# A gated cross-attention layer with a ternary FFN on one core: the order of the prologue and the dealing of PSUM banks are changed

**Trace summary.** The page is one execution under the profiler, slowest core; times in us unless marked ns, Lnnn a source line. Parts: engine busy times, 40 slices in busy tenths (PEclk is TensorE's granted clock), DMA queues, the critical chain, the costliest instruction groups (busy, mean ns, idle before and its releaser), DMA issues.

```text
span 478.2 us, 7997 instructions
## 1 busy us (share of the span) xinstructions
PE 434.2 (91%) x2934; PEld 265.4 (55%) x2934; DVE 285.4 (60%) x577; ACT 261.7 (55%) x584; POOL 155.7 (33%) x145
## 2 busy tenths in 40 slices
PE   0676989999898989899999999999998999999996
PEld 0355565757575756576656665455543456655553
DVE  2586676677868898864223843879896584122111
ACT  3464667777657777867367883677676540000000
POOL 1202011020238787851000002488658760000000
PEclk9996999999999999899999999999998999999999
DMA  7960286888419878579659733449987984100111
GB/s 226 297 258 2 86 287 248 286 293 320 155 45 365 301 244 325 183 242 374 227 192 336 237 116 133 151 145 251 225 208 213 259 136 91 56 35 34 41 49 37
DMA packets 51751, 92.18 MB, mean 193 GB/s; under 512 B 29664, under 2 KB 31712, under 8 KB 51584
## 3 DMA queue, kind: packets, MB, share of 16 engines
q1 hardware_dynamic: 51712, 91.67, 60.2%
HBM read 81.82 MB, written 3.28 MB: 178 GB/s over the span
## 4 chain that ended last, share of the span: by engine, by line
PE 59%; DVE 18%; ACT 7%; DMA 5%; issue 5%; POOL 4%; SPq 1%; ACTq 0%; POOLq 0%; DVEq 0%
PE pair L1187 23%; PE pair L1391 18%; PE pair L1219 5%; PE pair L1354 4%; DMA region_c<-ctx_t 3%; PE bank L1269 2%; DVE region_w L833 2%; ACT region_q L665 2%; DVE h_part L1066 2%; DVE wm L808 2%; POOL region_i L519 2%; ACT region_aw L734 2%; POOL region_i L539 2%; DMA region_aw<-region_c 2%; DVE region_w L901 1%
## 5 line engine op out<-in xcount | busy, mean ns | idle before, releaser
L1354 PE MATMUL pair<-region_w,region_q 128*128 128x512 fp8e4 (+1 forms) x448 | 89.7, 384 | 1.3 <-ACT region_aw L734 1.1
L519 POOL TENSOR_SCALAR region_i<-stage,wtot 128x1024 int16<-128x1024 f32 x64 | 74.4, 1172 | 47.4 <-DVE region_w L901 26.2
L1187 PE MATMUL pair<-region_x,region_w 128*128 128x400 f16 x384 | 71.8, 342 | 7.0 <-ACT region_h L614 4.6
L555 POOL TENSOR_TENSOR region_q<-region_q,srcp 100x400 f32<-100x400 f32 x32 | 38.2, 1194 | 110.1 <-DVE srcp L963 110.1
L1187 PE MATMUL pair<-region_aw 128*128 128x400 f16 x384 | 66.8, 333 | 0.0
L1354 PEld LDWEIGHTS pair<-region_w,region_q 128*128 128x128 bf16 (+1 forms) x448 | 39.3, 99 | 48.3 <-issue 2.6
L1187 PEld LDWEIGHTS pair<-region_x,region_w 128*128 128x128 f16 x384 | 37.0, 100 | 38.1 <-ACT region_h L614 8.3
L1187 PEld LDWEIGHTS pair<-region_aw 128*128 128x128 f16 x384 | 37.2, 98 | 26.3
L633 ACT ACTIVATE region_i<-stage 128x1024 bf16<-128x1024 f32 x45 | 47.7, 1060 | 4.7 <-DMA stage<-w 2.8
L1155 DVE TENSOR_TENSOR region_q<-pair,region_q 128x384 f32<-128x384 f32 (+1 forms) x16 | 9.2, 574 | 60.3 <-PE pair L1391 58.2
L1391 PE MATMUL pair<-region_aw,region_w 128*128 128x416 bf16 x256 | 45.2, 339 | 0.0
(11 more groups left out here) (158 smaller groups left out, 648.4 us busy)
## 6 DMA issues: line engine op xcount, KB each, us to landing
stage<-w SPq DMA_DIRECT2D x120, 512.0 KB, 4.7
region_w<-wq SPq DMA_DIRECT2D x8, 512.0 KB, 4.5
region_w<-wout SPq DMA_DIRECT2D x8, 512.0 KB, 5.5
region_w<-x_tok SPq DMA_DIRECT2D x8, 400.0 KB
region_x<-x_t SPq DMA_DIRECT2D x4, 800.0 KB, 6.9
region_w<-wkv SPq DMA_DIRECT2D x8, 256.0 KB, 4.5
out_t<-region_q SPq DMA_DIRECT2D x8, 208.0 KB, 1.9
out_t<-region_q SPq DMA_DIRECT2D x8, 192.0 KB, 1.9
```

Source lines behind the costliest of these rows:

```text
L519: nc.gpsimd.tensor_scalar(wint[:, int_slot(t), :], stage_tile(n), wtot[:, p // 2, 2:3], 0.0, ALU.mult, ALU.add).then_inc(w_int, 1)
L555: nc.gpsimd.tensor_tensor(sm[:, g % NSM], sm[:, g % NSM], srcp[:, g % 2, :].to_broadcast([S, HB, S]), ALU.mult).then_inc(normed, 1)
L1187: last = nc.tensor.matmul(out, wk[a], xk[b], start=(k == first and n == 0), stop=(k == final and n == 2))
L1354: last = nc.tensor.matmul(out[g * REST:g * REST + w, :], x, w1_q[:, j:j + 4, kk, :], start=(kk == 0), stop=(kk == KC - 1))
```

**Timings so far.**

| | before |
|---|---|
| median of 3 runs | 477.29 us (476.95 to 480.47) |
| profiled execution, its own time | 479.97 us |
| its span | 478.2 us |
| TensorE busy (PE) | 434.2 us, 91% |
| VectorE (DVE) / ScalarE (ACT) / GpSimd (POOL) busy | 285.4 / 261.7 / 155.7 us |
| chain that ended last | PE 59%, DVE 18%, ACT 7%, DMA 5%, issue 5% |
| HBM | 178 GB/s over the span |

**Computes.**

```python
# x [8,100,1024], ctx [8,722,256] (the causal mask leaves its first 100 rows), 16 heads of 64
q = layernorm(x) @ Wq.T
k, v = split(ctx @ Wkv.T)
p = softmax(causal(q @ k.T / 8))
x = x + tanh(g_attn) * ((p @ v) @ Wout.T)
# bitlinear: activations rounded to int8 by token, weights to -1, 0, 1 by mean(|w|)
x = x + tanh(g_ffn) * bitlinear(gelu(bitlinear(layernorm(x), w1)), w2)
```

**Change tried.**

- The context and the K/V weights of blocks 0 and 1 are loaded first. Each sequence of x comes as one transfer of 96 rows, and the last four rows of four sequences together; Wv's magnitudes are loaded after the first weight tiles.
- K and V of block 1 are projected in the prologue, with those of block 0, ahead of the transposes of x; ScalarE copies all four V units there.
- LN1's statistics: ScalarE takes sequences 0, 2 and 4, VectorE the other five. The second half's statistics and norm now stand ahead of the low parts in VectorE's order.
- The 16 transposes are called one by one; the last four stand between the first parts of a Q product.
- Banks: the three banks go to units in the order in which they begin, not in the order in which they end.
- In the slots, VectorE takes the minima of both heads of a pair at the even slot. An M product that stands ahead of a Q part is put after the first two k of that part.
- The context's magnitude is taken at the start of the kernel; the weights' part of it and MAX_V come one slot later.

```diff
-        slot_units = {-2: [(0, "K", 0), (0, "K", 1), (0, "M", 0), (0, "V", 0), (0, "V", 1)],
+        slot_units = {-2: [(0, "K", 0), (0, "K", 1), (0, "V", 0), (0, "V", 1), (1, "K", 0), (1, "K", 1),
+                           (1, "V", 0), (1, "V", 1), (0, "M", 0)],
...
-            slot_units[s] = [(c, "K", 0), (c, "K", 1)]
+            slot_units[s] = [(c, "K", 0), (c, "K", 1)] if c > 1 else []
...
-            slot_units[s + 3] = [(c, "V", 0), (c, "V", 1)]
+            slot_units[s + 3] = [(c, "V", 0), (c, "V", 1)] if c > 1 else []
...
-        slot_units[2] = [MAX_V] + slot_units[2]
+        slot_units[3] = [MAX_V] + slot_units[3]
...
+        begun = []
+        for s in sorted(slot_units):
+            begun += sorted((u for u in slot_units[s] if u not in begun), key=lambda u: (u[1] != "M" or s < 0, NUMBER[u]))
+            begun += [u for (at, u), ks in part_of_q.items() if at == s and u not in begun]
+        BANK = {u: n % 3 for n, u in enumerate(begun)}
+        LAST_IN = dict(zip(begun[3:], begun))
...
+        EVEN = S // 16 * 16
+        SUMMED = [0, 2, 4]
...
+            def load_x(half):
+
+                bs = slice(half * HB, (half + 1) * HB)
+                sp.dma_start(x_rows[EVEN:S, bs, :], x_tok[bs, EVEN:S, :].rearrange("b t f -> t b f"))\
+                    .then_inc(x_rest_in[half], 16)
+                for b in range(half * HB, (half + 1) * HB):
+                    sp.dma_start(x_rows[0:EVEN, b, :], x_tok[b, 0:EVEN, :]).then_inc(x_in[b], 16)
...
-            for b in range(4):
-                sp.dma_start(x_rows[:, b, :], x_tok[b]).then_inc(x_in[b], 16)
+            sp.dma_start(ctx_sb[:], ctx_t).then_inc(ctx_in, 16)
+            load_wkv(0)
+            load_wkv(1)
+            load_x(0)
             load_wq(0)
-            load_wkv(0)
-            sp.dma_start(ctx_sb[:], ctx_t).then_inc(ctx_in, 16)
-            for b in range(4, B):
-                sp.dma_start(x_rows[:, b, :], x_tok[b]).then_inc(x_in[b], 16)
+            load_x(1)
             load_wq(1)
-            load_wkv(1)
-            sp.dma_start(wv_all, wv).then_inc(wv_in, 16)
...
# ScalarE
-            ln1_sums(1)
-            ln1_sums(3)
-            ln1_root(0)
             copy_unit(0, "K", 0)
             copy_unit(0, "K", 1)
-            ln1_sums(5)
-            for m in range(4):
+            ln1_sums(0)
+            copy_v(0, 0)
+            ln1_sums(2)
+            copy_v(0, 1)
+            ln1_root(0)
+            copy_unit(1, "K", 0)
+            copy_unit(1, "K", 1)
+            ln1_sums(4)
+            copy_v(1, 0)
+            copy_v(1, 1)
+            for m in range(3):
                 copy_xn(m)
+            ln1_root(1)
             split_hi(0)
-            for m in range(4, KC):
+            for m in range(3, 2 * KC):
                 copy_xn(m)
-            ln1_sums(7)
-            ln1_root(1)
             copy_unit(0, "Q", 0)
-            for m in range(KC, 2 * KC):
-                copy_xn(m)
             split_hi(1)
             copy_unit(0, "Q", 1)
...
# VectorE
-            ln1_stats(0)
-            ln1_stats(2)
+            ctx_magnitude()
+            ln1_stats(1)
+            ln1_stats(3)
+            ln1_norm(0)
             dve.wait_ge(consts_made, 4)
             largest(0)
-            ln1_norm(0)
-            ln1_stats(4)
+            ln1_stats(5)
+            ln1_stats(6)
             scale(0)
-            for m in range(3):
-                xn_low(m)
-            ln1_stats(6)
-            for m in range(3, KC):
+            ln1_stats(7)
+            ln1_norm(1)
+            for m in range(4):
                 xn_low(m)
             split_lo(0)
-            copy_v(0, 0)
-            copy_v(0, 1)
-            ln1_norm(1)
+            for m in range(4, 2 * KC):
+                xn_low(m)
             largest(1)
-            for m in range(KC, 2 * KC):
-                xn_low(m)
             scale(1)
             split_lo(1)
...
-                dve.wait_ge(scores_done, s + 1)
-                nc.vector.tensor_reduce(least[:, s % 2, :],
-                                        bank[3 + s % 2][0:S, 0:HALF].rearrange("p (b k) -> p b k", b=HB),
-                                        AX.X, ALU.min).then_inc(min_done, 1)
+                for g in (s, s + 1) if s % 2 == 0 else ():
+                    dve.wait_ge(scores_done, g + 1)
+                    nc.vector.tensor_reduce(least[:, g % 2, :],
+                                            bank[3 + g % 2][0:S, 0:HALF].rearrange("p (b k) -> p b k", b=HB),
+                                            AX.X, ALU.min).then_inc(min_done, 1)
...
# TensorE
-            project(0, "K", 0)
-            project(0, "K", 1)
-            project(0, "M", 0)
-            turn_x(0)
-            project(0, "V", 0)
-            project(0, "V", 1)
-            project(0, "Q", 0)
-            turn_x(1)
+            for unit in slot_units[-2]:
+                project(*unit)
+            for m in range(KC + 4):
+                turn_x(m)
+            for n in range(4):
+                project(0, "Q", 0, range(n, n + 1))
+                turn_x(KC + 4 + n)
+            project(0, "Q", 0, range(4, KC))
+            project(0, "Q", 1, range(4))
             project(1, "M", 0)
-            project(0, "Q", 1)
+            project(0, "Q", 1, range(4, KC))
             for s in range(NGROUP + 3):
                 if s < NGROUP and s % 2 == 0:
                     scores(s // 2)
+                held = []
                 for unit in slot_units.get(s, []):
-                    project(*unit, part_of_q.get((s, unit), range(KC)))
+                    ks = part_of_q.get((s, unit), range(KC))
+                    if unit[1] == "M" and unit is not slot_units[s][-1] \
+                            and slot_units[s][slot_units[s].index(unit) + 1][1] == "Q":
+                        held.append(unit)
+                    elif held:
+                        project(*unit, ks[:2])
+                        project(*held.pop())
+                        project(*unit, ks[2:])
+                    else:
+                        project(*unit, ks)
```

More of the change, by code:

```diff
@@ L159, in flamingo_layer @@
         x_in = [sem(f"x_in{b}") for b in range(B)]
+        x_rest_in = [sem(f"x_rest_in{half}") for half in range(2)]
         ctx_in, g_in = (sem(n) for n in ("ctx_in", "g_in"))
@@ L211, in flamingo_layer @@
         slot_units[4 * (KC - 1) - 2] = slot_units.pop(4 * (KC - 1) - 3)
-        slot_units[2] = [MAX_V] + slot_units[2]
+        slot_units[3] = [MAX_V] + slot_units[3]
         for s, job in job_slot.items():
-            slot_units[s + 1] = [(job, "M", 0)] + slot_units.get(s + 1, [])
+            units = slot_units.get(s + 1, [])
+            lead = [u for u in units[:1] if u[1] == "K"]
+            slot_units[s + 1] = lead + [(job, "M", 0)] + units[len(lead):]
         part_of_q = {}
@@ L242, in flamingo_layer, with x_loaded @@
         AT = {job: n for n, job in enumerate(ORDER)}
+        EVEN = S // 16 * 16
+        SUMMED = [0, 2, 4]
+        OWN = [slice(1, HB, 2), slice(HB + 1, B)]
+        NSUMMED = [2, 3]
+        def x_loaded(e, b):
+            e.wait_ge(x_in[b], 16)
+            e.wait_ge(x_rest_in[b // HB], 16)
         def job_data(job):
@@ L452, in _ @@
                 load_tile(n)
+            sp.dma_start(wv_all, wv).then_inc(wv_in, 16)
             load_wq(2)
@@ L577, in ln1_sums @@
             def ln1_sums(b):
-                act.wait_ge(x_in[b], 16)
-                if b > 1:
-                    act.wait_ge(ln1_act, b // 2)
+                n = SUMMED.index(b)
+                x_loaded(act, b)
+                if n:
+                    act.wait_ge(ln1_act, n)
                 nc.scalar.activation(scratch, x_rows[:, b, :], ACT.Copy, accum_out=sums[:, 0, b:b + 1])\
                     .then_inc(act_own, 1)
-                act.wait_ge(act_own, b // 2 * 2 + 1)
+                act.wait_ge(act_own, 2 * n + 1)
                 nc.scalar.mul(tiny[:, 7, b:b + 1], sums[:, 0, b:b + 1], -1.0 / H).then_inc(act_own, 1)
-                act.wait_ge(act_own, b // 2 * 2 + 2)
+                act.wait_ge(act_own, 2 * n + 2)
                 nc.scalar.activation(scratch, x_rows[:, b, :], ACT.Square, bias=tiny[:, 7, b:b + 1],
@@ L610, in copy_unit @@
                     act.wait_ge(scores_done, 4 * (c - 1))
-                src = bank[NUMBER[c, kind, half] % 3][:, 0:HALF]
+                src = bank[BANK[c, kind, half]][:, 0:HALF]
                 t = slice(half * HALF, (half + 1) * HALF)
@@ L616, in copy_unit, with copy_v @@
                     nc.scalar.activation(q_T[:, c % 2, t], src, ACT.Copy, scale=wi[:, c:c + 1]).then_inc(qk_out, 1)
+            def copy_v(c, half):
+                projected(act, (c, "V", half))
+                nc.scalar.copy(v_rows[:, c % 2, half * HB:(half + 1) * HB, :],
+                               bank[BANK[c, "V", half]][0:S, :].rearrange("p (b f) -> p b f", b=HB))\
+                    .then_inc(v_out, 1)
             def sign_tile(t):
@@ L814, in find_peak @@
```

(56 more changed lines are left out.)

**Forecast.** TensorE was taken to wait before the first scores and be the busiest engine after them. Gains of 6 (K and V), 2 (earlier scores) and 2 us (other edits) take 477.3 to 467.3 us, range 459 to 476.

**Outcome.** New time over old: 0.9923, so faster.

| | before | changed |
|---|---|---|
| median of 22 runs each | 477.99 us | 474.21 us |
| lowest, highest | 476.46, 481.09 | 471.87, 477.99 |
| ratio, 95% interval | | 0.9923 (0.9905 to 0.9941) |
| profiled execution, its span | 479.97, 478.2 us | 473.54, 471.7 us |

The kernel is 0.8% (3.7 us) faster: the direction of the forecast, 0.4 of its size, and inside the band of 1%. The two traces differ by more, 6.5 us of span, because the profiled execution of the kernel before took 2.0 us more than its median and that of the changed kernel 0.7 us less.

A forecast was written before the change was run, and what follows sets the result against it.

The forecast's parts named there:

- TensorE waits for the context and starts near 6 us once it comes first: Prologue: the first product waits until 15.98 us for the queued context transfer; loading the context first starts TensorE near 6 us.
- The first scores come 2 us earlier, because LN1's chain stays long: Prologue: transposes and two Q products still wait for LN1, so first scores come about 2 us earlier, near 49 us.
- K and V: 7.0 us of TensorE work, 6 us of it gained: First attention slots: block 1's 7.0 us leaves full TensorE; 6 counted, as VectorE and weight transfers can end some slots last.
- 2 us from paired minima, the place of the weight peaks and the banks: Rest of attention: these edits act on the 7.3 us that TensorE idles in 80 us, counted as 2 us gained.
- The strongest way to the other side: Prologue: transposes stall on five banks, clock falls, first scores 8 us later, giving 480 us; slower by over 1%: 0.09.

The follow-up runs named there:

- the last experiments: New prologue alone (0.9975), slots' edits alone (0.9974), and K and V back with ScalarE's new order (0.9945); the kernel before, timed beside them, took 477.82 us.

**Why the prediction was right in direction and wrong in size.**

**The main cause.** The change is 3.7 us faster, not 10, because moving K and V of block 1 out of the first attention slots, counted as 6 us, won nothing: with them put back alone the kernel took 0.9919 of the time before, with them moved 0.9923, uncertain by about 1.8 us. The move left TensorE 6.6 us less to do there, but ScalarE held it back. In ScalarE's program order the exponentials that free the banks of the next scores stood behind the high part of a weight block (1.16 us) and the sum of a weight tile (1.05 us). TensorE waited 3.24 us for them. Still within that wait its clock fell to the lower level, 1.2 GHz, for about 6.8 us (63.4 to 70.2 us, an estimate from the mean clocks of 0.69 and 0.90 in the microseconds from 63 and from 70), and the stretch behind the wait, from one pair of scores products to the next, took 14.13 us. Both halves were shown by themselves. With dummy products in the hole, same work otherwise, that stretch took 11.28 us, though the kernel as a whole gained only about 1 us, within the noise. With the two ScalarE steps put behind the exponentials the whole kernel came to 0.9858 of the time before, 3.1 us better than the change as it was made.

The Trainium skill describes this in "TensorE: Matmul & The Clock Gate", section "HAM oscillation — how this bites in real kernels", for a matmul kernel whose TensorE waits for transfers: when the wait is long enough, the work that follows it starts at the throttled clock. The trace agrees: granted clock 1.00 up to 63 us, 2 us into the wait, and 0.50 when the work starts again.

**Point by point.**

- *TensorE waits for the context and starts near 6 us once it comes first*: right; 5.69 us instead of 15.98, and it is now the K/V weights that it waits for.
- *The first scores come 2 us earlier, because LN1's chain stays long*: right in size, and so in its reason. The new prologue alone is worth 0.25%, 1.2 us (0.1 to 2.3). In the changed kernel TensorE idles for 6.8 us (24.0 to 30.8 us) between the first five transposes and the sixth, while VectorE does the other statistics and the second norm ahead of the low parts that free the banks; the transposes and Q parts behind that run at half clock until about 39.5 us. The two traces alone say 4.0 us, but the old prologue itself took 48.9 us in one execution and 51.3 in another, and the new one 47.1 to 48.9. The wait, in TensorE's timeline of the changed kernel:

```profile
30.78 0.43 PE L1216 MATMUL pair<-ident,region_w 100*128 100x100 f32 x1 [6.78 <-DVE region_x L927]
```

- *K and V: 7.0 us of TensorE work, 6 us of it gained*: the step that failed. The work was sized nearly rightly (2.95 + 3.66 = 6.6 us in the slots before; the mean over all blocks says 7.0), and in the prologue it cost nothing (the first scores start at 47.3 to 48.2 us in three traces with it and at 47.1 to 48.9 in three without). But a full engine was taken for the only limit. 1 us was allowed for slots that VectorE or the weight transfers end last; it was ScalarE that ended them, and its price was the hole and the clock. With ScalarE's two steps put later in both kernels, the one with the move and the one without, it gave 4.2 us by the ratios (1.6 to 6.8) and 3.1 us in the traces. That is less than 6.6 us, chiefly because TensorE then waits 3.7 us in that stretch instead of 1.1, of it 1.2 and 1.3 us for ScalarE and 0.9 us for VectorE.
- *2 us from paired minima, the place of the weight peaks and the banks*: not shown. Alone they gave 0.26%, 1.2 us, with an interval from -0.4 to 2.8 us. Waits changed hands: between 80 and 205 us TensorE waited 4.6 us for banks, 3.8 us for peaks and 4.2 us for exponentials before (12.6 us), and afterwards 8.8 us for banks that VectorE frees by reading the peaks and 2.5 us for exponentials (11.3 us). The 8.8 us come in four waits of up to 2.67 us, and whether the clock falls behind them decides: with these edits alone it fell behind two, and from the eighth pair of scores products to the sixteenth it took 90.9 us instead of 88.6 before; in the changed kernel it did not fall there, and it took 87.7. The kernel before, waits of TensorE in 80 to 205 us (waited for: us in total, times, longest):

```profile
PE pair L1187 <- ACT region_h L614: 4.6, 4, 1.6
PE pair L1240 <- ACT region_q L665: 4.2, 5, 1.5
PE pair L1210 <- DVE region_d L810: 3.8, 5, 1.1
```

  The changed kernel:

```profile
PE pair L1226 <- DVE wg L852: 8.8, 4, 2.7
PE pair L1279 <- ACT region_q L701: 2.5, 4, 0.7
```

- *The strongest way to the other side*: the mechanism named (transposes stalled on their five banks, then a lower clock) did happen, 6.8 us of it, but not its size: the first scores still came earlier. Its sum is loose: 477.3 + 8 - 6 is 479.3 us, and 477.3 with the 2 us of the slots' other edits.
- *The range, 459 to 476 us*: the measured 474.2 us lies in it although the largest term failed. That is the width of the range, not the mechanism.

**What to carry to other kernels.**

Before work is taken from a full engine, lay the other engines' programs over the same stretch: what is gained is only the distance to the next limit, and an engine that works in order can hold a ready step back behind steps that nobody waits for. A hole on TensorE of a few us can be paid again in the clock behind it (here 2.85 us behind 3.24, and about 1.6 us behind seven of twelve waits of 2.67), so the work that fills a hole should be moved only together with what holds the hole open. And a difference of a few us between two traces of one execution each is no measure of a part: run the part alone.

**What the runs showed of the hardware.**

A wait of TensorE of 3.24 us cost another 2.85 us in clock behind it, and a row of products that nobody reads (3.31 us of them) in its place kept the granted clock at 1.00.

A wait of 2.67 us for a bank stands at the same two places in all six kernels that have the new dealing of banks. Of these twelve waits, one execution each, five were followed by a full clock (13.3 us for the stretch, granted clock 1.00) and seven by a lower one (14.8 to 15.0 us, granted clock 0.88 or 0.89). So the same wait has either outcome, and one trace does not tell which is the rule.

A program varies with it: the granted clock over the span was 0.968 to 0.982 in the 22 executions of the changed kernel (471.87 us at 0.982, 477.17 us at 0.968). In those of the kernel before, timed beside the last experiments, it was 0.982 to 0.996. At medians of about 0.972 and 0.989 the time at half clock is, by estimate, 2 x 0.028 x 472 = 26 us against 2 x 0.011 x 476 = 10 us. The profiled execution of the changed kernel shows where: of 24 us in all (2 x 0.025 x 472), 13 lie ahead of the first scores (2 x 0.14 x 47.3), where the transposes wait for their banks, and 7 behind the wait of 3.24 us. So the change, with TensorE at work 10 us earlier, runs longer at half clock; what that costs in all, no run isolates.
